# Two mask products in eight tiles instead of four, the other tiles by a magnitude pass

## The diff under test

Only the tiles 1 and 5 of every eight keep the mask product. Tiles 3 and 7 get the huge value in `graph_turned` and the magnitude pass, like the even tiles. The mask buffer shrinks to two tiles; the prologue marks the turned adjacency in three VectorE operations per block of columns instead of two.

```diff
+def has_mask(t):
+    return t % 4 == 1
+
+def magnitudes_to(g):
+    return sum(not has_mask(k) for k in range(g + 1))
...
-                for k, value in enumerate((LARGE, NEAR_ONE)):
-                    nc.vector.tensor_scalar(part[:, k::2], adj_hi[:, k::2, cols].bitcast(F32), 0.0, value, ALU.is_equal,
+                for keys, value in ((slice(0, NT, 2), LARGE), (slice(1, NT, 4), NEAR_ONE), (slice(3, NT, 4), LARGE)):
+                    nc.vector.tensor_scalar(part[:, keys], adj_hi[:, keys, cols].bitcast(F32), 0.0, value, ALU.is_equal,
                                             ALU.mult).then_inc(s_gz, 1)
-                dve.wait_ge(s_gz, 2 * t + 2)
+                dve.wait_ge(s_gz, 3 * t + 3)
...
-        mask = mem.new("mask", [P, NT // 2, N], F8, 1)
+        mask = mem.new("mask", [P, NT // 4, N], F8, 1)
...
                     last = nc.tensor.matmul(scores[:, g % 2, half(a)], y[part(a), j % 2, t * P:(t + 1) * P],
-                                            x_turned[part(a), n % 2], start=True, stop=(t % 2 == 0))
-                if t % 2 == 1:
+                                            x_turned[part(a), n % 2], start=True, stop=not has_mask(t))
+                if has_mask(t):
...
-                                                    mask[:, t // 2, half(a)], start=False, stop=True)
+                                                    mask[:, t // 4, half(a)], start=False, stop=True)
...
             def exp_tile(g):
-                if g % 2 == 1:
+                if has_mask(g):
                     act.wait_ge(s_sub, g + 1)
                     nc.scalar.activation(place(g), place(g), ACT.Exp).then_inc(s_exp, 1)
                 else:
-                    act.wait_ge(s_abs, g // 2 + 1)
+                    act.wait_ge(s_abs, magnitudes_to(g))
                     nc.scalar.activation(place(g), place(g), ACT.Exp, scale=-1.0).then_inc(s_exp, 1)
...
-                if 0 <= g - LAG_ABS < TILES and (g - LAG_ABS) % 2 == 0:
+                if 0 <= g - LAG_ABS < TILES and not has_mask(g - LAG_ABS):
                     abs_tile(g - LAG_ABS)
...
-                    for k in range(NT // 2):
-                        nc.vector.tensor_scalar(mask[:, k], graph[:, 2 * k + 1], 0.0, None, ALU.is_equal,
+                    for k in range(NT // 4):
+                        nc.vector.tensor_scalar(mask[:, k], graph[:, 4 * k + 1], 0.0, None, ALU.is_equal,
                                                 saturate=False).then_inc(s_mz, 1)
```

More of the change, by code:

```diff
@@ L1160, in pipeline @@
                         nc.vector.scalar_tensor_tensor(out=turned[:, t], in0=turned[:, t],
-                                                       scalar=NEAR_ONE if t % 2 else LARGE, in1=turned[:, t],
+                                                       scalar=NEAR_ONE if has_mask(t) else LARGE, in1=turned[:, t],
                                                        op0=ALU.not_equal, op1=ALU.mult).then_inc(s_gen, 1)
@@ L1166, in pipeline @@
                 else:
-                    for k in range(NT // 2):
-                        nc.vector.tensor_scalar(mask[:, k], graph[:, 2 * k + 1], 0.0, None, ALU.is_equal,
+                    for k in range(NT // 4):
+                        nc.vector.tensor_scalar(mask[:, k], graph[:, 4 * k + 1], 0.0, None, ALU.is_equal,
                                                 saturate=False).then_inc(s_mz, 1)
-                    dve.wait_ge(s_mz, NT // 2)
+                    dve.wait_ge(s_mz, NT // 4)
                     nc.vector.memset(junk[:], 0.0).then_inc(s_mask, 1)
```

## The computation

```python
def gat_layer(x, graph, W, b):
    h = x @ W
    s = jnp.einsum('bnd,bmd->bnm', h, h) * graph
    s = jnp.where(s == 0.0, NEG_INF, s)          # NEG_INF = -1e16
    a = jax.nn.softmax(s, axis=2)
    return jnp.einsum('bnm,bmd->bnd', a, h) + b

heads = jax.vmap(lambda W, b: gat_layer(flow_x, graph, W, b))(Wh, bh)
...
x = jax.nn.leaky_relu(cat, negative_slope=0.01)
out = gat_layer(x, graph, W_out, b_out)
```

## Where the time went without the edit

| what | before |
|---|---|
| time, median of 3 runs (lowest to highest) | 1809.13 us (1805.18 to 1810.63) |
| the profiled execution's own time | 1811.19 us |
| its span | 1809.4 us |
| TensorE matmul busy | 1630.8 us, 90% |
| VectorE busy | 1592.5 us, 88% |
| GpSimd busy | 1500.0 us, 83% |
| ScalarE busy | 1101.3 us, 61% |
| mean granted TensorE clock | 0.971 |

### One profiled run, no edit

One profiled execution on the slowest core, in us unless ns is written; L12 is line 12 of the kernel. 1 busy time (PEld: TensorE's weight loads), 2 busy tenths in 40 slices (PEclk: granted clock), 3 DMA queues, 4 the chain that ended last, 5 costly groups with the idle time before them and its releaser, 6 DMA issues.

```text
span 1809.4 us, 22558 instructions
## 1 busy us (share of the span) xinstructions
PE 1630.8 (90%) x7658; PEld 592.1 (33%) x7658; DVE 1592.5 (88%) x2161; ACT 1101.3 (61%) x1351; POOL 1500.0 (83%) x715
## 2 busy tenths in 40 slices
PE   3897379999999999999999999999999999998873
PEld 3785123333333333333333333333333332232210
DVE  2557699999999999999999999999999999889864
ACT  2200036767677777777677676677767766665564
POOL 0204259999999999999999999999999999887874
PEclk9998699999999999999999999999999999999986
DMA  7001101111111111111111111111111112233211
GB/s 167 1 7 29 24 24 42 37 48 48 42 37 36 54 48 36 37 54 42 42 42 42 45 45 42 42 37 42 55 42 37 43 39 65 57 83 89 60 48 47
DMA packets 90055, 83.94 MB, mean 46 GB/s; under 512 B 62578, under 2 KB 65202, under 8 KB 89940
## 3 DMA queue, kind: packets, MB, share of 16 engines
q1 hardware_dynamic: 78548, 79.14, 14.5%
q10 hardware_dynamic: 11392, 3.34, 1.1%
HBM read 75.24 MB, written 7.21 MB: 46 GB/s over the span
## 4 chain that ended last, share of the span: by engine, by line
PE 22%; DVE 18%; POOL 16%; issue 16%; DMA 12%; ACT 4%; SPq 1%; POOLq 0%; DVEq 0%
POOL ring L1068 13%; DVE junk L1185 12%; PE scores L820 8%; PE mixed L847 7%; DMA recip_scratch<-recip 4%; DMA recip_b<-recip_scratch 4%; DMA max_b<-max_scratch 3%; POOL mixed_n L1076 3%; DVE ring L1189 3%; PE scores L827 2%; ACT ring L962 2%; PE small L805 1%; PE extra L882 1%; DMA max_scratch<-max_rows 1%; ACT acted L1010 1%
## 5 line engine op out<-in xcount | busy, mean ns | idle before, releaser
L1068 POOL TENSOR_TENSOR ring<-ring,max_b 128x1024 f32<-128x1024 f32 x576 | 1350.4, 2379 | 56.8 <-DMA max_b<-max_scratch 54.0
L1185 DVE CUSTOM_DVE_ANT_0 junk<-scores,graph 128x1024 bf16<-128x1024 f32 x576 | 700.9, 1217 | 51.7 <-PE scores L820 48.3
L1189 DVE SCALAR_TENSOR_TENSOR ring<-scores,graph_turned 128x1024 f32<-128x1024 f32 x576 | 702.6, 1220 | 0.0
L820 PE MATMUL scores<-x_turned,y 64*128 64x512 f32 x2304 | 625.7, 628 | 28.8 <-DVE ring L1189 27.7
L847 PE MATMUL mixed<-ring,x_rows 128*64 128x512 f32 x2304 | 552.9, 599 | 16.1 <-ACT ring L962 16.0
L957 ACT ACTIVATE ring<-ring 128x1024 f32<-128x1024 f32 x288 | 304.2, 1056 | 225.8 <-POOL ring L1068 223.9
L820 PEld LDWEIGHTS scores<-x_turned,y 64*128 64x128 f32 x2304 | 183.9, 185 | 423.1 <-issue 216.4
L965 ACT ACTIVATE ring<-ring 128x1024 f32<-128x1024 f32 x288 | 300.7, 1044 | 0.0
L962 ACT ACTIVATE ring<-ring 128x1024 f32<-128x1024 f32 x288 | 300.0, 1042 | 0.0
L847 PEld LDWEIGHTS mixed<-ring,x_rows 128*64 128x64 f32 x2304 | 161.4, 138 | 247.8 <-issue 152.4
L827 PE MATMUL scores<-mask,far 128*64 128x512 fp8e4 x1152 | 181.0, 394 | 0.0
(11 more groups left out here) (133 smaller groups left out, 916.7 us busy)
## 6 DMA issues: line engine op xcount, KB each, us to landing
max_b<-max_scratch SPq DMA_DIRECT2D x72, 512.0 KB, 3.7
recip_b<-recip_scratch SPq DMA_DIRECT2D x144, 128.0 KB, 2.9
graph<-in_adj SPq DMA_DIRECT2D x8, 512.0 KB, 8.9
y<-h_scratch SPq DMA_DIRECT2D x32, 128.0 KB, 4.6
x<-in_x ACTq DMA_DIRECT2D x8, 256.0 KB, 5.3
x_scratch<-rows SPq DMA_DIRECT2D x8, 256.0 KB, 2.6
x_rows<-x_scratch SPq DMA_DIRECT2D x16, 128.0 KB, 2.5
sum_scratch<-mixed_s SPq DMA_DIRECT2D x128, 2.0 KB
```

Of the source, the lines that this page charges most:

```text
L820: last = nc.tensor.matmul(scores[:, g % 2, half(a)], y[part(a), j % 2, t * P:(t + 1) * P], x_turned[part(a), n % 2], start=True, stop=(t % ...
L1068: nc.gpsimd.tensor_tensor(place(g), place(g), max_b[:, j % 2], ALU.subtract).then_inc(s_sub, 1)
L1185: nc.vector.tensor_tensor_reduce(out=junk[:], in0=scores[:, g % 2], in1=graph[:, t], scale=1.0, scalar=LOWEST, op0=ALU.mult, op1=ALU.max, ...
L1189: nc.vector.scalar_tensor_tensor(out=place(g), in0=scores[:, g % 2], scalar=TINY, in1=turned[:, t], op0=ALU.add, op1=ALU.mult).then_inc(s_ ...
```

## Timing with the edit

Change in run time: -0.31%.

Over 14 runs of each kernel the change takes 1802.65 us (1797.16 to 1806.93) against 1808.75 us (1802.29 to 1812.05). The ratio is 0.9969, with a 95% interval of 0.9958 to 0.998: faster, by a third of a per cent. The profiled executions have spans of 1804.6 us (after) and 1809.4 us (before). The one after, 1806.41 us, is near the upper end of its 14, so the stages read from it hold to some 4 us only.

The account below looks back on a forecast made before the run. GpSimd was taken as the floor, about 20.0 us a job against 20.4 taken; up to 0.4 us won less 0.1 given back, net 0.25 to 0.3 over 72 jobs, about 19 us, gave 1790 us, range 1772 to 1814.

Parts of the forecast that it names:

- 0.4 us a job: Attention stage: most of GpSimd's 9.2 us wait for reciprocals in the 460 us stretch should go, up to 0.4 us a job.
- GpSimd as the floor of the head jobs: Attention's middle stretch: GpSimd's shifts plus normalisation cost about 20.0 us a job, against 20.4 taken; the gap is waits.
- With TensorE off the limit, VectorE can run further ahead, the reciprocals come earlier: Attention jobs: about 1.2 us a job less on TensorE lets VectorE lead, saving up to 0.4 us a job.
- I give back 0.1 us a job: Attention loop through ScalarE's copy of row maxima and their spread: ScalarE delays there cost GpSimd directly, 0.1 us a job.
- strongest way to slower: Attention jobs: added passes delay ScalarE's copy of maxima by 0.6 us or more every job, ending near 1825 us; slower 0.20.
- Over 72 jobs: All attention jobs: the net gain of 0.25 to 0.3 us a job holds over 72 jobs, about 19 us.
- I count nothing: Prologue: a third VectorE pass replaces the second over the same elements, counted as no cost.

## Review

### Why the prediction was right in direction and wrong in size

Forecast were 1790 us, 19 us less, in a range of 1772 to 1814 us; measured were 1802.65 us, 6.1 us less. The direction was right and the time lies in the range; the size was three times too large.

**The main cause of what was measured.** Two effects nearly cancel. Taking two mask products from TensorE, without the passes on ScalarE, brought the kernel from 1809.47 to 1788.6 us. Adding the passes gives back most of it: the ratio to the kernel before is 0.9895 without them and 0.9969 with them, 0.74% or 13 us. The prediction had 0.4 us a job for the first, 29 us in 72 jobs, and 0.1 us a job for the second, 7 us. Both terms were off to the same side. By the traces, one execution of each, the passes cost 5 us of the 13 in the head jobs (1193.7 us without and 1198.8 us with them, for 59 of them) and the rest after them, in the output jobs and the tail (304.2 us without, 315.3 us with them; the execution with them was 3.8 us above its kernel's median). With the passes alone, and all mask products kept, the kernel took only 5 us longer than before, so the two halves do not add up.

**GpSimd as the floor of the head jobs: right.** The prediction took 20.0 us a job for GpSimd and the waits for reciprocals and maxima as all that can be won. With the reciprocals taken one tile earlier, and all four mask products kept, the head jobs run at 20.14 us each and the kernel takes 1787.91 us. With the whole change and the same early reciprocals they run at 20.18 us.

**"With TensorE off the limit, VectorE can run further ahead, the reciprocals come earlier": this step failed.** TensorE was not on the limit, although its matmuls were busy for 98% of the stretch. VectorE hardly got ahead either: between the store of the reciprocals and the moment at which GpSimd can use them there are 5.28 us on average before and 5.41 us after (63 head jobs). The reciprocals were late because in about every fourth head job a 16 KB block of instructions began to be fetched 0.95 us behind the issue of their store, nine of the store's 144 packets started only as the block ended, and the store took 3 us instead of 1.4. With fewer TensorE instructions (57 blocks instead of 62) the blocks mostly fall earlier beside the store, and the wait falls from 22.4 to 7.0 us. When tiny matmuls kept the number of instructions and cut about half as much TensorE time, the blocks and the waits came back (62 blocks, 14.8 us in that kernel's fastest execution) and the kernel took 1814.56 us, as long as with all mask products at full size and the added passes (1814.63 us). So the 0.4 us a job had a real wait under it but the wrong lever: 15.4 us in 59 periods, 0.26 us a job. That fewer of them came late after the change was luck: where the blocks fall was no part of the forecast. That the block holds up the store is read from the packets (in all 15 of the slow stores before that have a block of this queue, nine start as it ends). That it is TensorE's block is argued from the number of blocks, which follows TensorE's matmuls and weight loads in all eight kernels: 62 blocks for 16,007, 58 for 14,855 and 57 for 14,711. Whether the other half of TensorE's time has a part in where the blocks fall is not shown.

**"I give back 0.1 us a job": right for the head jobs, wrong for the output jobs.** The added passes delay the copy of the row maxima on ScalarE, and GpSimd waits for their spread. In the head jobs the copy came 0.07 us later, 2.02 us after the end of the fifth shift instead of 1.95, and that cost about 5 us for 59 of them, 0.09 us a job. In the output jobs ScalarE has squares and copies of its own around the same place: in the five jobs from the last head job on, the copy began 2.59 us after that shift with the passes and 1.94 us without. GpSimd's wait for the maxima from 1600 to 1740 us rose from 5.1 to 12.0 us, and with the passes alone to 10.5 us. The delay of 0.6 us that the prediction named in its strongest way to slower did occur, but in the output jobs alone. How much of the rise it explains is open: with the change kept out of the output jobs that wait was still 11.4 us, though ScalarE began the copy 0.04 us after the matmuls that feed it. The kernel as a whole took 1797.86 us then, 5 us less than with the whole change.

**"Over 72 jobs": wrong.** The gain was read in a stretch of head jobs and multiplied by all jobs. The output jobs, with the last head jobs, and the tail lost 5.9 us in the profiled execution, where the prediction counted a gain.

**"I count nothing" for the third VectorE pass of the prologue: small, but not nothing.** Each block of columns has 0.42 + 2 x 0.28 us of passes in place of 2 x 0.42, 1.1 us in eight blocks. The first shift came at 241.9 to 244.1 us in the three profiled kernels with two passes and at 245.7 to 246.5 us in the five with three.

### What to carry to other kernels

- Where three engines are within a few per cent of one another, look for the engine whose own work explains the period, and then for what it waits on in the long periods only. Here the periods of 21 us among those of 20 us pointed to one late 4 KB store, and one line that took the reciprocals a tile earlier was worth 21.6 us, more than three times the change.
- A gain read in one stretch holds for that stretch; output jobs and prologue have their own order of work and their own limits and want their own row.
- To price a trade between two engines, run each half alone: here the halves were -1.05% and +0.29% against the kernel before, but the second cost +0.74% on top of the first. Halves that share a waiting loop need not add up, so the pair has to be run as well.

### What the hardware showed that was not expected

A fetch of instructions can double the time of a small DMA beside it: the store of 4 KB took about 1.4 us with no block close behind it and about 3 us with one that began 0.95 us after its issue. The moment counts: with blocks 0.2 to 0.5 us behind the store it took 2.2 to 2.5 us. The packets show why: nine of the store's 144 started only as the block ended, and the store landed 1.03 to 1.18 us after that end. So the number of instructions of an engine that does not set the pace can move the time of a kernel: GpSimd's waits for reciprocals in the head jobs were 7.0 us with 57 blocks and 14.8 us with 62, and the kernels took 1802.65 and 1814.56 us. (The second also has some TensorE time back, so not all of the 12 us need be the blocks.)

A block is not the only thing that makes this store slow. With the reciprocals taken one tile earlier and all mask products kept, the store was issued about 1.1 us behind the 512 KB spread of the maxima, and all 59 took 2.0 to 3.2 us with no block beside them; VectorE's longer lead covered that. With the whole change and the same earlier reciprocals, the eleven stores with a block beside them took 3.85 to 4.83 us and the other 48 at most 3.2 us.
